# State products on 32-row quarters, carried sums in four column groups, the adapter in 64-wide blocks, and a new order of the stages

**Trace summary.** The page is one execution under the profiler, slowest core; times in us unless marked ns, Lnnn a source line. Parts: engine busy times, 40 slices in busy tenths (PEclk is TensorE's granted clock), DMA queues, the critical chain, the costliest instruction groups (busy, mean ns, idle before and its releaser), DMA issues.

```text
span 799.8 us, 15556 instructions
## 1 busy us (share of the span) xinstructions
PE 769.5 (96%) x4817; PEld 593.8 (74%) x4817; DVE 616.2 (77%) x1412; ACT 338.0 (42%) x669; POOL 568.9 (71%) x650
## 2 busy tenths in 40 slices
PE   6999999999999999999999999999999999999983
PEld 4777778687776877778677786877778687777752
DVE  6787786968778787777968778797777968778764
ACT  7534433444443443533444443444434444443321
POOL 4767868587776867868587776858768587776853
PEclk9999999999999999999999999999999999999997
DMA  3212142331413324142332413224141332313332
GB/s 119 80 56 77 44 128 67 91 121 43 131 47 113 93 54 132 47 126 67 94 118 53 130 40 122 81 64 125 48 136 54 105 106 55 132 42 99 83 106 69
DMA packets 79056, 69.98 MB, mean 87 GB/s; under 512 B 40307, under 2 KB 66686, under 8 KB 78974
## 3 DMA queue, kind: packets, MB, share of 16 engines
q1 hardware_dynamic: 78830, 68.86, 29.1%
q10 hardware_dynamic: 144, 0.13, 0.1%
HBM read 60.57 MB, written 8.39 MB: 86 GB/s over the span
## 4 chain that ended last, share of the span: by engine, by line
PE 63%; DVE 26%; issue 6%; SPq 2%; ACT 1%; DMA 1%; POOL 1%; DVEq 0%; ACTq 0%; POOLq 0%
PE vbank L428 14%; PE xbank L428 11%; PE xbank L555 7%; PE xbank L565 6%; PE vbank L613 6%; DVE blended L1310 6%; PE vbank L461 5%; PE abank L585 3%; DVE stats L1226 3%; DVE prod L1189 3%; DVE xbank L1271 3%; DVE y L1287 3%; DVE xbank L1276 2%; PE abank L513 2%; PE xbank L597 2%
## 5 line engine op out<-in xcount | busy, mean ns | idle before, releaser
L1062 POOL TENSOR_TENSOR temporal<-temporal,prod 128x480 f32<-128x480 f32 (+14 forms) x480 | 352.0, 733 | 144.9 <-DVE prod L1191 111.6
L428 PE MATMUL vbank<-mods,lagw 128*128 128x512 f32 (+8 forms) x864 | 225.3, 376 | 0.7 <-POOL mods L1030 0.7
L428 PEld LDWEIGHTS vbank<-mods,lagw 128*128 128x128 f32 x864 | 139.1, 189 | 33.0 <-issue 16.5
L1189 DVE TENSOR_TENSOR prod<-vbank,g 128x480 f32<-128x480 f32 (+7 forms) x256 | 136.7, 534 | 17.8 <-PE vbank L461 11.6
L1310 DVE TENSOR_TENSOR blended<-vbank,bw 128x512 f32<-128x512 f32 x192 | 121.8, 683 | 30.5 <-PE vbank L613 30.3
L613 PE MATMUL vbank<-grows,modrows 64*128 64x256 f32 x768 | 100.8, 394 | 1.5 <-DVE prod L1189 0.9
L428 PE MATMUL xbank<-xs,wg 128*128 128x512 f32 x360 | 95.1, 406 | 0.0
L1085 POOL TENSOR_TENSOR rows<-y,rows 128x1024 f32<-128x1024 f32 x30 | 71.5, 2384 | 27.7 <-DVE y L1256 26.5
L461 PE MATMUL vbank<-mod,lagw_far 128*128 128x32 f32 (+6 forms) x448 | 90.7, 284 | 0.0
L613 PEld LDWEIGHTS vbank<-grows,modrows 64*128 64x128 f32 x768 | 68.7, 186 | 22.5 <-issue 12.7
L461 PEld LDWEIGHTS vbank<-mod,lagw_far 128*128 128x128 f32 x448 | 80.3, 188 | 2.9
(11 more groups left out here) (137 smaller groups left out, 1143.0 us busy)
## 6 DMA issues: line engine op xcount, KB each, us to landing
rows<-in_rows SPq DMA_DIRECT2D x128, 192.0 KB, 3.3
w<-in_w SPq DMA_DIRECT2D x256, 64.0 KB, 2.7
xT<-in_xT SPq DMA_DIRECT2D x16, 512.0 KB, 3.9
xn<-in_x SPq DMA_DIRECT2D x16, 512.0 KB, 3.8
out_dram<-y SPq DMA_DIRECT2D x15, 512.0 KB, 3.0
blended<-in_wgT SPq DMA_DIRECT2D x1, 512.0 KB, 5.1
out_dram<-y SPq DMA_DIRECT2D x2, 256.0 KB, 2.2
blended<-in_wsT SPq DMA_DIRECT2D x1, 256.0 KB, 4.2
```

What stands on the lines that cost most here:

```text
L428: last = pe.matmul(out, w(a), x(b), start=start and i == 0, stop=stop and i == 2)
L1062: pool.tensor_tensor(to, to, frm, ALU.add).then_inc(lags_added, 1)
L1189: last = dve.tensor_tensor(to[:, :, NK * j:T], bank[:, :, NK * j:T], g[s.par][:, e, :, 0:T - NK * j], ALU.mult)
```

**Starting point.**

| | before |
|---|---|
| time, median of 3 | 802.76 us (801.5 to 803.88) |
| the profiled execution: time, span | 801.59 us, 799.8 us |
| TensorE matmul (PE) busy | 769.5 us, 96% |
| TensorE weight load (PEld) busy | 593.8 us, 74% |
| VectorE (DVE) busy | 616.2 us, 77% |
| GpSimd (POOL) busy | 568.9 us, 71% |
| ScalarE (ACT) busy | 338.0 us, 42% |
| chain of waits that ends last, by engine | PE 63%, DVE 26%, issue 6% |

**Reference program.**

```python
# x: (128 sequences, 64 steps, 256 channels); layer 0, then layer 1, both residual
ctx = causal_ema(x, tau_ctx)                                  # h = alpha * h + x_t over the steps
wg = sigmoid(concat([x, ctx], -1) @ Wg.T + bg)
gated = x * wg
h1 = gelu(x @ Wn1.T + bn1)                                    # 64 hidden
mod = 0.5 + sigmoid(h1 @ Wn2.T + bn2)                         # 128 modulators d
traces = [causal_ema(gated * mod[..., d:d+1], tau_raws[d]) for d in range(128)]
temporal = einsum('dbtc,dc->btc', traces, softmax(blend, 0))
gate = sigmoid(temporal @ Wtemp.T + btemp)
soma = gelu(x @ Wsoma.T + bsoma)
out = (soma * gate) @ Wout.T
x = x + layernorm(out) * gamma + beta
# layer 1: an adapter chosen by the language of the sequence
w1, w2 = W1[language], W2[language]                           # 256 -> 64 -> 256
h = relu(x @ w1 + b1[language])
y = x + h @ w2 + b2[language]
return x + layernorm(y) * gamma1[language] + beta1[language]
```

**Modification.**

- A sequence's rows are now kept as two halves of 32 steps, each of two chunks (`NI`, `HT`). A state product contracts one half, 32 rows, instead of 64. Twelve state products for each half tile remain, in groups of four that lie on four row quarters of TensorE and go to four PSUM banks: two groups, then one. The ring banks of the states go from 6 to 8 for each half tile; four of them hold 256 columns instead of 512.
- `carried` puts its sums on four groups of 32 output columns throughout; before, its last four products of each half tile lay on two.
- The adapter's first product is cut into 64 columns by 64 outputs, two blocks side by side, its second one into four blocks of 64 rows by 64 outputs. The first one's result takes one ScalarE bank instead of two, with half as many ReLUs.
- On VectorE, products that reorder the steps (`gated_soma`, `gated_x`) and `add_carried` are cut in two, `blended_states` has eight instructions for each half tile instead of six, and `decayed_rows` two instead of three.
- The order of the stages is another one on all four engines (TensorE's is shown), and the load of the next x also waits for the modulator's first product.

```diff
+NI = 2
+HSEQ, HT = SEQ * NK // NI, NI * L
...
-    lag0:0-1 modT:0 lag0:2-8 lag1:0-1 state0:0-1 lag1:2 state0:2-5 lag1:3-5 state1:0-1 lag1:6 state1:2-5
-    lag1:7-8 carryT:0-2
+    lag0:0-2 modT:0 lag0:3-5 state0:0-7 lag0:6-8 lag1:0-1 state1:0-3 lag1:2-3 state1:4-7 lag1:4-8 carryT:0-2
...
                 if s.front and s is not SECOND_LAST:
                     sp.wait_ge(g_ready, EH * (n + 2))
+                    sp.wait_ge(act_filled, s.act("n1") + 1)
                     load_xT(n + 2)
...
-            def tail_w1(s, h):
-                if h == 0:
-                    pe.wait_ge(act_taken, s.act("yT", 1) + 1)
-                    pe.wait_ge(w1_loaded, 16 * SEQ * s.n)
-                fill_act(s.act("w1", h))
+            def down(bank, h, q, k):
+                at, p = slice(q * T, (q + 1) * T), 2 * h + q // 2
+                return pe.matmul(bank[h * H:(h + 1) * H, at], w1[:, p, k, (q % 2) * H:(q % 2 + 1) * H],
+                                 yT[:, k, h * HALF + q * T:h * HALF + (q + 1) * T], start=(k == 0), stop=(k == EH - 1))
+            def up(h, q):
+                b, i = q % 2, q // 2
+                half = slice(h * H, (h + 1) * H)
+                return pe.matmul(xbank[h][b * T:(b + 1) * T, i * E:(i + 1) * E], hid[half, q, :], w2[half, q, :],
+                                 start=True, stop=True)
+            def tail_w1(s):
+                pe.wait_ge(act_taken, s.act("yT", 1) + 1)
+                pe.wait_ge(w1_loaded, 16 * SEQ * s.n)
+                fill_act(s.act("w1"))
+                for q in range(PAIRS):
+                    for k in range(EH):
+                        for h in range(2):
+                            last = down(a_bank(s, "w1"), h, q, k)
+                last.then_inc(act_filled, 1)
+            def tail_w2(s):
+                pe.wait_ge(w2_loaded, 16 * SEQ * s.n)
+                pe.wait_ge(act_taken, s.act("w1") + 1)
+                if s.front:
+                    pe.wait_ge(g_ready, EH * (s.n + 2))
                 for i in range(2):
-                    p = 2 * h + i
-                    for k in range(EH):
-                        last = pe.matmul(a_bank(s, "w1", h)[:, i * P:(i + 1) * P], w1[:, p, k, :],
-                                         yT[:, k, p * P:(p + 1) * P], start=(k == 0), stop=(k == EH - 1))
-                last.then_inc(act_filled, 1)
-            def tail_w2(s, h):
-                if h == 0:
-                    pe.wait_ge(w2_loaded, 16 * SEQ * s.n)
-                pe.wait_ge(act_taken, s.act("w1", h) + 1)
-                if s.front:
-                    pe.wait_ge(g_ready, EH * (s.n + 1) + h + 1)
-                for i in range(2):
-                    p = 2 * h + i
-                    last = pe.matmul(xbank[h][:, i * E:(i + 1) * E], hid[:, p, :], w2[:, p, :],
-                                     start=True, stop=True)
-                last.then_inc(held_filled, 1)
+                    for b in range(2):
+                        for h in range(2):
+                            last = up(h, 2 * i + b)
+                            if i == 1 and b == 1:
+                                last.then_inc(held_filled, 1)
             def states(s, h, i):
@@ -605,36 +633,51 @@
                     pe.wait_ge(dve_taken, s.dve("modT") + 1)
                 if i == 0:
                     pe.wait_ge(act_taken, s.act("grows", h) + 1)
-                fill_dve(s.dve(f"state{h}", 2 * i + 1))
-                for c in range(2):
-                    p, k = (2 * h + i, c) if i < 2 else (2 * h + c, NK - 2)
+                if i == 0:
+                    fill_dve(s.dve(f"state{h}", 3))
+                    for k in range(2):
+                        for q in range(2):
+                            for b in range(2):
+                                rows_b = early_rows(q, b)
+                                at = (h ^ k) * E
+                                m = pe.matmul(v_bank(s, f"state{h}", 2 * q + b)[:, at:at + E],
+                                              modrows[rows_b, k, h + 2 * q, :], grows[rows_b, h + 2 * q, :], start=True, stop=True)
+                                if k == 1:
+                                    m.then_inc(dve_filled, 1)
+                    return
+                fill_dve(s.dve(f"state{h}", 7))
+                for q in range(2):
                     for b in range(2):
-                        half = slice(b * T, (b + 1) * T)
-                        m = pe.matmul(v_bank(s, f"state{h}", 2 * i + b)[:, c * E:(c + 1) * E], modrows[half, k, p, :],
-                                      grows[half, p, :], start=True, stop=True)
-                        if c == 1:
-                            m.then_inc(dve_filled, 1)
+                        rows_b = late_rows(q, b)
+                        pe.matmul(v_bank(s, f"state{h}", 4 + 2 * q + b)[:, 0:E], modrows[rows_b, 0, h + 2 * q, :],
+                                  grows[rows_b, h + 2 * q, :], start=True, stop=True).then_inc(dve_filled, 1)
             def carried(s, h):
                 if s is FIRST:
-                    pe.wait_ge(carrypow_ready, 1)
+                    pe.wait_ge(carrypow_ready, 3)
                 fill_act(s.act("carry", h))
-                pe.wait_ge(dve_taken, s.dve(f"state{h}", 5) + 1)
+                pe.wait_ge(dve_taken, s.dve(f"state{h}", 7) + 1)
                 bank = a_bank(s, "carry", h)
-                def from_state(at, col, q, b, k):
-                    return pe.matmul(bank[2 * L * at:2 * L * (at + 1), col:col + E], carrypow[:, L * (1 - b):L * (3 - b)],
-                                     blended[:, q, b, k, :], start=(b == 0), stop=(b == 1))
-                for b in range(2):
-                    for k in range(NK - 2):
+                def from_states(at, group, start, stop):
+                    powers = carrypow[:, at * L:(at + 2) * L]
+                    for q in range(2):
+                        for b in range(2):
+                            tile = slice(2 * L * (2 * q + b), 2 * L * (2 * q + b + 1))
+                            last = pe.matmul(bank[tile, 0:E], powers, blended[:, group, q, b, :], start=start, stop=stop)
+                    return last
+                from_states(3, 1, True, False)
+                last = from_states(5, 3, False, True)
+                if h == 1:
+                    for b in range(2):
                         for q in range(2):
-                            from_state(2 * k + q, 0, q, b, k)
-                for b in range(2):
-                    for q in range(2):
-                        last = from_state(2 * h + q, E, q, b, NK - 2)
+                            for i in range(2):
+                                tile = slice(2 * L * (2 * q + i), 2 * L * (2 * q + i + 1))
+                                last = pe.matmul(bank[tile, E:2 * E], carrypow[:, L * (1 - b):L * (3 - b)],
+                                                 blended[:, 2 * i, q, b, :], start=(b == 0), stop=(b == 1))
                 last.then_inc(act_filled, 1)
...
                 heavy(lag_banks, 0, 0, 2)
                 if s is FIRST:
                     front_soma(FILL, 0)
-                heavy(mod_turned)
-                if s is FIRST:
-                    pe.wait_ge(dve_const, dve_step("decays"))
-                tail(tail_temporal, 0)
+                    pe.wait_ge(dve_const, dve_step("decays2"))
+                heavy(lag_banks, 0, 2, 3)
                 if s is FIRST:
                     front_soma(FILL, 1)
-                heavy(lag_banks, 0, 2, 5)
+                heavy(g_rows, 0)
+                heavy(g_rows, 1)
+                heavy(mod_turned)
+                tail(tail_temporal, 0)
+                heavy(lag_banks, 0, 3, 6)
+                tail(tail_temporal, 1)
+                heavy(states, 0, 0)
+                front(front_n1)
+                tail(tail_out, 0)
+                front(front_mod)
+                heavy(states, 0, 1)
+                tail(tail_out, 1)
                 if s is FIRST:
                     biases_by_language()
-                front(front_n1)
-                tail(tail_temporal, 1)
-                heavy(g_rows, 0)
-                heavy(lag_banks, 0, 5, 7)
-                tail(tail_out, 0)
-                tail(tail_out, 1)
-                heavy(lag_banks, 0, 7, 9)
-                heavy(lag_banks, 1, 0, 1)
+                heavy(lag_banks, 0, 6, 9)
+                heavy(lag_banks, 1, 0, 2)
                 front(front_gate, 0, 0)
-                heavy(g_rows, 1)
-                heavy(lag_banks, 1, 1, 2)
-                heavy(states, 0, 0)
-                front(front_mod)
-                heavy(lag_banks, 1, 2, 3)
                 front(front_gate, 0, 1)
-                tail(tail_yT, 0)
-                heavy(states, 0, 1)
-                heavy(states, 0, 2)
-                tail(tail_yT, 1)
-                heavy(lag_banks, 1, 3, 5)
-                front(front_gate, 1, 0)
-                front(front_gate, 1, 1)
-                tail(tail_w1, 0)
```

(173 more changed lines are left out.)

154 lines of the change are left out of this document (65 added, 89 removed).

**Effect.** Faster: a run takes 6.8% less time than it did.

The changed kernel takes 749.05 us (median of 4, 746.49 to 749.78), against 803.32 us of the kernel before in the same series: the ratio is 0.9321, with a 95% interval of 0.9293 to 0.935. The profiled execution has a span of 747.4 us.

The account below looks back on a forecast made before the run. The prediction took TensorE to bound the steady state. Savings of 82 us on TensorE alone would give 721 us; with about 30 us back as waits it forecast 752 us, range 730 to 782.

Parts of the forecast that it names:

- The mechanism that the prediction added up: On TensorE, four concurrent products cost what one costs, so the states' 100.8 us halve if row quarters run together.
- the strongest way to slower: State groups need all four banks at once; TensorE standing through each pass's evictions would give about 865 us; slower 0.08.
- the forecast's 9 us a pass: Length of the eight big and eight small evictions of each pass, through which TensorE might stand, against 5 us saved.
- slower 8%: Chance given to the changed kernel being slower, beside faster 0.89 and same 0.03.
- 50, 15 and 17 us: TensorE time to be saved on the states, the carried sums and the adapter's second product, in that order.
- The adapter's first product was left out: No TensorE saving was counted for this product: twice as many loads of smaller weights replace the old ones.
- the 82 of the forecast: Sum of the TensorE savings in us, which alone would give 721 us.
- VectorE's term: About eleven more VectorE instructions a pass, at most 2.3 us a pass, 37 us in all: 616 up to 653 us.
- the one product less of the forecast: One VectorE product fewer, counted against the added instructions in the at most 2.3 us a pass.
- 30 us come back as waits: With TensorE and VectorE so near each other in a ring of four banks, about 30 us return as waits.
- VectorE's nearness: VectorE's up to 653 us of work against some 688 of TensorE, given as the reason for waits.

**Why the prediction was right, and where its sum was off.**

**The main cause: TensorE bounds the steady passes, and the cut products take less of its time.** Before, TensorE was busy 99.51 of 100 us, after 92.51 of 93. State products on 32 rows run four at a time instead of two: with 64 rows again and all else as changed the kernel took 780.28 us instead of 749.05, so that part alone is worth 31 us. With the adapter's products whole again it took 765.54 us: 16.5 us. The carried sums in four column groups were not run alone; their place in TensorE's timeline fell by 0.85 us a pass, which makes 14 us over 16 passes. Together that is some 61 us against the measured gain of 54 us (803.32 to 749.05), so by this sum, with the carried part argued from its place alone, these products carry all of it. The mechanism that the prediction added up, concurrent groups of four on TensorE, is the one that the runs show. That small products on a quarter of the rows run up to four times as dense is also what the Trainium skill has, in TensorEngine Tiling (Array Packing), section Theoretical Speedup; here sixteen records on quarters took 1.15 us, where pairs on halves took 2.00.

**The new order is the condition, not the gain.** The prediction named as the strongest way to slower that a state group needs all four ring banks at once and TensorE would stand through their evictions, at about 865 us. With the same products in nearly the old order the kernel took 862.27 us. That this lies so near to 865 is luck: TensorE's matmuls waited 25 us in all for the states' evictions there, not the forecast's 9 us a pass; 38.5 us more were waits ahead of the first state group for lag products, 28.3 us for `add_carried`. With one state group moved right behind the other the kernel took 830.19 us: TensorE then waits some 2.8 us a pass for VectorE, and the modulator's product behind the wait runs at about half the clock (0.50 granted in the pass read). As an estimate from the three parts above, the new order with the old products would take some 810 us (749 + 31 + 16.5 + 14), no less than the 803 of before; no run tried it. The changed order puts the modulator's and output products, or the gate, carried and adapter stages, between what fills the ring and what needs it next. The prediction gave slower 8% and priced it by the evictions' length, without naming the stages that stand beside the states in the new order. The diff would have answered that: it shows the output products and the modulator's products around them.

**The states, the carried sums and the adapter's second product were each sized somewhat too large.** The forecast took off 50, 15 and 17 us of TensorE's time; busy times fell by 41 (100.8 to 59.5), 11 (61.7 to 51.0) and 14 us (34.7 to 20.4, with the share of the drain, the end of the run behind the last pass). Each group of four state records costs a little more than the 0.25 us that was assumed: two groups take 0.71 us and four 1.15, so that the start of a stretch is paid over less work.

**The adapter's first product was left out, and should not have been.** The forecast took twice as many smaller weight loads for no gain. Its place fell from 1.76 to 1.08 us a pass, busy time by some 14 us. Before, a record of it started every 112 ns; after, a pair of half as wide ones every 58 ns. So it too was cheaper. The four busy times fell by 81 us against the 82 of the forecast, but that is luck: the three terms above were too large and this one was missing.

**VectorE's term had the wrong sign.** The forecast raised its busy time from 616 to at most 653 us; it fell to 606.8. Eleven more instructions were priced at 0.27 us each from one pair of rows. But the two halves of the gated input cost 2 x 416 ns where the one instruction had cost 1,098 (35.1 us in all, then 23.9); `decayed_rows`, the one product less of the forecast, went from 30.1 to 20.5 us; and the states' evictions, eight instead of six, rose only from 121.8 to 125.9 us.

**Some of it did come back, but mostly elsewhere than forecast.** The forecast let 30 us come back as waits of TensorE and VectorE for each other in the ring. The four busy times fell by 81 us and the kernel by 54, so 27 us did not show; but the rows of the waits of TensorE's matmuls for VectorE add up to 12 us before and 19 after, only 7 us more. (TensorE's busy time as a whole fell by 63 us: the rows overlap where one stage runs into the next, and others rose, as the output product's from 54.2 to 59.8 us in its two halves.) By places, the cut products gave 4.95 us a pass, and the pass fell by 4.29 us: 0.66 us x 15, about 10 us, went back into other stages, above all into the place of the output product (3.27 to 3.72 us). That product itself is hardly slower: each half takes 1.99 us. But the modulator's second product now stands behind its first half, and the load of its weights waits until ScalarE has made the modulator's hidden units `h` (7.4 us over 15 passes):

```profile
423.00 1.99 PE L580 MATMUL xbank<-wo,gate 128*128 128x256 f32 x8
424.45 0.47 ACT L860 ACTIVATE h<-abank,cols 128x256 f32<-128x256 f32 x1
425.04 0.33 PEld L542 LDWEIGHTS abank<-h,wn 64*128 64x128 f32 x4 [0.45 <-ACT h L860]
```

So part of what came back is a wait for ScalarE, which the prediction did not name. And 15 passes of 4.29 us would be 64 us, where the kernel gained 54: about 10 us went at the ends of the run, where the pipeline is not full. The largest single wait is at the start of the drain, first before, then after:

```profile
769.53 3.09 PE L653 MATMUL xbank<-temporal,wt 128*128 128x256 f32 x8 [1.89 <-DVE temporal L1326]
```

```profile
715.80 3.75 PE L696 MATMUL xbank<-temporal,wt 128*128 128x256 f32 x8 [6.43 <-DVE y L1316]
```

The first product of the drain waits 6.43 us instead of 1.89: from 706.69 to 715.65 us VectorE works through both halves of the second norm and residual, with the last `add_carried` among them. VectorE's nearness, the reason that the prediction gave, is real but smaller: with 32 us more of VectorE work in the run the kernel took 763.74 us, 14.7 us more. How much of the 10 us inside the passes it explains beside the wait for ScalarE stays open; no run took VectorE work away, and none moved the modulator's second product. That 752 lies 3 us from the measured 749.05 therefore owes something to errors that cancel.

**What to carry to other kernels.**

Where one engine is busy 99% of the steady state, price a change by the places of its stages in that engine's timeline, and check the sum with runs that undo one part each: here two runs gave 31 and 16.5 us and a place in the timeline some 14, against 54 measured. The state products that fill four banks of the ring at once were cheaper for TensorE here, but it took work that needs no bank behind them; one stage in the wrong place cost 81 us, more than the whole change had given. The Trainium skill warns of that side in TensorEngine Tiling (Array Packing), section PSUM Bottleneck: after a speedup by tiling the copies out of PSUM may become the bottleneck; the wait of 2.86 us for the evictions, with that one stage moved, agrees.

**What the runs showed of the hardware.**

- The order of products within a burst on four row quarters did not matter here: with the two products of a quarter issued behind each other, the records still started in fours, 13 ns apart instead of 7, the second products of all quarters behind the first ones, and the kernel took 749.08 us. The Trainium skill, TensorE: Matmul & The Clock Gate, section The mechanism, says of matmuls that they start strictly in program order; the starts in this trace do not agree for products on different row quarters, and the measurement decides here.
- A wait of TensorE of some 2.8 us in each pass cost 5.1 us a pass, of which 0.4 us were a second wait: after it the granted clock was 0.50 (1.2 GHz) in the next stages, and the first product there took nearly twice as long (1.97 us against 1.08 in the pass shown).
- One VectorE instruction that reorders 512 columns took 1,098 ns, two of 256 columns over half the blocks each 416 ns. Why was not tested.
